# A two-layer graph kernel: second walk in steps of two columns, a ring of 16 groups in its first half, own rows reloaded, Pool program unrolled

### What does this kernel compute?

```python
# N = 6250 nodes, D = 256, E = 106250 edges sorted by dst, each node has a self loop, R = 16 relations
msg = h[edge_src] + relvectors[edge_rel]
red = segment_sum(msg, edge_dst, N)
y   = gru_cell(red, h)                       # layer 0
x1  = layernorm(x + y)

deg = segment_sum(1, src) ; deg_rsqrt = rsqrt(deg)      # layer 1, both with further self loops
msgs = (deg_rsqrt[src] * deg_rsqrt[dst])[:, None] * (x1 @ W.T)[dst]
out = layernorm(x1 + segment_sum(msgs, src, N))
```

### What was edited?

The second walk's group becomes 2 columns (104 groups, 152 steps a chunk; 608 steps in all instead of 400). The ring is still freed and filled in groups of 4 columns, but in the first two chunks it has 16 of them (64 columns): the added eight lie in `sums0`, whose copy of `x1` is no longer kept there. In its place, `g` is read back from `gdram` into `sums0` after chunk 1, and the last stage multiplies by `deg` where it multiplied `W`'s product by `deg_rsqrt`. SyncE runs 8 groups ahead of the releases in the wide half and 4 in the rest. Pool's loops are written out, with the index columns read from `tidx` and not from a copied list. The second walk's plan takes one more round, since three chunks of 152 steps fill a bank. The permutation's one-hots come every fourth step instead of every third.

```diff
-H1 = 4
+H1 = 2
+HR = 4
 S1 = 4
 RING1 = 8
+WIDE1 = 2 * RING1
+SPLIT1 = 2 * (C // CH // HR)
+SPARE = -(-RING1 * HR * D // W0)
 NG1 = G // H1
+NGR = G // HR
...
+        arena = sb("arena", [P, ahead_of + B * W0])
+        rows, sums0 = arena[:, 0:ahead_of], arena[:, ahead_of:ahead_of + B * W0]
...
@@ SyncE
+            sp.wait_ge(s_redc, SPARE)
+            sp.sem_inc(s_free[1], RING1)
+            for s in range(S):
                 released(0, free_i, NG - S + s, J)
-                sp.sem_inc(s_free[1], 2)
+                sp.sem_inc(s_free[1], RING1 // S)
...
+            for group in range(CH * NGR - RING1):
+                released(1, free1_i, group, CH * J1)
+                if group < SPLIT1 - WIDE1 + RING1 or group >= SPLIT1:
+                    sp.sem_inc(s_free[1], 1)
+                elif group == SPLIT1 - 1:
+                    for k in range(2):
+                        sp.wait_ge(s_gst[k], (NT + 1 - k) // 2 * 16)
+                        sp.sem_inc(s_go, 1)
+                if SPLIT1 <= group < SPLIT1 + NT // FG:
+                    own_again((group - SPLIT1) * FG)
...
+                if group < SPLIT1:
+                    arrived(1, group + RING1)
+                elif group >= SPLIT1 + RING1 // 2:
+                    arrived(1, group + RING1 // 2)
...
@@ Pool
-                with pool.Fori(0, turns // 4) as i:
-                    for p in range(4):
-                        issue(1, gdram[:, :], S1, H1, D, s_tix, i * 4 + (a + p), (a + p) % 4, base=half(a + p))
...
+                for grp in range(g * NGR, (g + 1) * NGR):
+                    pool.wait_ge(s_free[1], grp + 1)
+                    if grp < RING1:
+                        pool.wait_ge(s_grp[0], NG - S + 1 + grp * HR // H)
+                    else:
+                        pool.wait_ge(s_grp[1], 2 * (grp - RING1 + 1))
+                    pool.sem_inc(s_go, 1)
+                    for k in range(min(HR, COLS - grp * HR)):
+                        slot, column = grp % RING1 * HR + k, grp * HR + k
+                        place = (sums0 if grp < SPLIT1 and grp % WIDE1 < RING1 else rows)[:, slot * D:slot * D + D]
+                        pool.indirect_dma_start(
+                            place, None, gdram[:, :],
+                            bass.IndirectOffsetOnAxis(ap=tidx[:, column:column + 1], axis=0)
+                        ).then_inc(s_rows[slot], 16)
...
@@ VectorE
-                V.scalar_tensor_tensor(part, ps[:, (5, 7)[t % 2], 0:D], deg_rs[:, t:t + 1], sums0[:, t * W0:t * W0 + D],
+                V.scalar_tensor_tensor(part, sums0[:, t * W0:t * W0 + D], deg[:, t:t + 1], ps[:, (5, 7)[t % 2], 0:D],
                                        ALU.mult, ALU.add).then_inc(s_whole, 1)
...
-                    walk_second(at, at + 3 * U, permute_in(1, 0, perm1, 3, U))
+                    walk_second(at, at + 4 * U, permute_in(1, 0, perm1, 4, U))
...
@@ ScalarE
-                    act.wait_ge(s_x1, t - (U - 1))
...
-                A.activation(sums0[:, bass.ds(t * W0, D)], yc[:, m, :], ACT.Identity,
-                             scale=rs[:, bass.ds(t, 1)]).then_inc(s_x1, 1)
...
@@ PE, walk_step
-                q, stride, ring = ((H, RS, S), (H1, D, RING1))[n]
+                q, stride, ring = ((H, RS, S), (H1, D, RING1 * HR // H1))[n]
...
+                if n and wide:
+                    half = RING1 * HR // H1
+                    at = at + ((group + (half - 1)) & half) * (ahead_of // half)
```

More of the change, by code:

```diff
@@ L34 @@
 PAD_KEY = NT * P
+COLS = -(-E // P)
 REAL_P = E // C
@@ L90 @@
 EPS = 1e-5
-assert NG1 + NT - 1 == J1 and PUTS[-1][0] + PUTS[-1][1] == ROOTS[-1] and S == S1 == U and NB - THIRDS * U == 2 and WIN + 3 * U + 4 * W8 == J and BATCHES + 2 == NB and WIN % U == 0 and (J1 - (3 * THIRDS + 2) * U) % (5 * U) == 0 and not any(t % U for t in ROOTS) and NT % 2 == 1 and NT % FG == 0 and NG % (2 * S) == 0 and NG1 // S1 % 4 == 1 and C % (2 * SC) == 0 and J % U == 0 and J1 % U == 0
-assert C * P >= E and C % (S * H) == 0 and RND % U == 0 and SUB % CH == 0 and NG1 % S1 == 0 and CH * NG1 % RING1 == 0 and RING1 * H1 <= S * H and RING1 * D * H1 <= S * H * RS and G % PB == 0
+assert NG1 + NT - 1 == J1 and PUTS[-1][0] + PUTS[-1][1] == ROOTS[-1] and S == S1 == U and NB - THIRDS * U == 2 and WIN + 3 * U + 4 * W8 == J and BATCHES + 2 == NB and WIN % U == 0 and J1 > 4 * U * (THIRDS + 1) and not any(t % U for t in ROOTS) and NT % 2 == 1 and NT % FG == 0 and NG % (2 * S) == 0 and NGR // S1 % 4 == 1 and HR == 2 * H1 and C % (2 * SC) == 0 and J % U == 0 and J1 % U == 0
+assert C * P >= E and C % (S * H) == 0 and RND % U == 0 and SUB % CH == 0 and NGR % S1 == 0 and CH * NGR % RING1 == 0 and RING1 * HR <= S * H and RING1 * D * HR <= S * H * RS and 3 * J1 <= 512 and CH == 4 and G % PB == 0
 assert WIN >= NG + U and B * SUB <= 1024 and FIRST + 2 * (NT - 1) + 1 < WIN
@@ L258, in build @@
         deg_rs = sb("deg_rs", [P, NT])
-        rows = sb("rows", [P, (S * H + 1) * RS - R])
+        deg, deg_inv = sb("deg", [P, NT]), sb("deg_inv", [P, NT])
+        ahead_of = (S * H + 1) * RS - R
+        arena = sb("arena", [P, ahead_of + B * W0])
+        rows, sums0 = arena[:, 0:ahead_of], arena[:, ahead_of:ahead_of + B * W0]
         plain = KC * P
@@ L293, in build @@
         xt = sb("xt", [P, 2, D])
[L295 removed]
+        at1 = [RING1 * HR * D]
         def late(*shape, dt=F32):
@@ L316, in build @@
         joint = words16(flat[:, places + columns:places + 3 * columns], PB, 2 * G)
-        spare = [words16(onehot[:, u, H1:H, :].rearrange("p k v -> p (k v)")[:, 0:2 * G], 2, 2 * G) for u in range(U)]
+        spare = [words16(onehot[:, u, HR:H, :].rearrange("p k v -> p (k v)")[:, 0:2 * G], 2, 2 * G) for u in range(U)]
         perm1 = [(words16(flat[:, 0:places], PB, P), words16(flat[:, places:places + columns], PB, G),
@@ L366, in build @@
         s_whole = sem("s_whole")
-        s_rd, s_h, s_gev, s_x1, s_o = (sem(n) for n in ("s_rd", "s_h", "s_gev", "s_x1", "s_o"))
+        s_rd, s_h, s_gev, s_again, s_o = (sem(n) for n in ("s_rd", "s_h", "s_gev", "s_again", "s_o"))
         def counted(j):
@@ L384, in group_of, with slot1 @@
                 LAST_ROOTS[0][0] // U + k for k, (a, n) in enumerate(LAST_ROOTS) if a <= t < a + n)
+        def slot1(k, chunks=1):
+            return ps[:, 7, k * J1:(k + chunks) * J1]
         def weight_tiles():
@@ L431, in _, with arrived @@
                              a[REAL_P * C:E].rearrange("(p c) -> p c", p=1)).then_inc(s_edges, 16)
[L433 to L437, removed]
+            def arrived(n, group):
+                h = (H, HR)[n]
+                for column in range(group * h, min((group + 1) * h, COLS)):
+                    slot = column % (S * H)
+                    sp.wait_ge(s_rows[slot], (column // (S * H) + 1 + n * -(-(COLS - slot) // (S * H))) * 16)
+                sp.sem_inc(s_grp[n], 1 + n)
             def released(n, table, at, steps):
@@ L442, in released @@
                 sp.wait_ge(s_mm[n], done)
[L444 to L462, removed]
+            for group in range(S // 2):
+                arrived(0, group)
+            sp.wait_ge(s_plan_rd, 1)
+            for group in range(NG - S):
+                released(0, free_i, group, J)
+                sp.sem_inc(s_free[0], 1)
+                arrived(0, group + S // 2)
+            for group in range(NG - S // 2, NG):
+                arrived(0, group)
             for k in range(2):
@@ L466, in _, with own_again @@
                 sp.sem_inc(s_go, 1)
-            for s in range(RING1 // 2):
+            sp.wait_ge(s_redc, SPARE)
+            sp.sem_inc(s_free[1], RING1)
+            for s in range(S):
                 released(0, free_i, NG - S + s, J)
-                sp.sem_inc(s_free[1], 2)
-            first_groups(1, RING1, H1)
-            groups(1, free1_i, CH * NG1, RING1, H1, CH * J1)
+                sp.sem_inc(s_free[1], RING1 // S)
+            def own_again(t):
+                tiles = min(FG, NT - 1 - t)
+                sp.dma_start(sums0[:, t * W0:(t + tiles) * W0].rearrange("p (s w) -> p s w", w=W0)[:, :, 0:D],
+                             gdram[t * P:(t + tiles) * P, :].rearrange("(s p) d -> p s d", p=P)).then_inc(s_again, 16)
+            for group in range(RING1):
+                arrived(1, group)
+            sp.wait_ge(s_plan_rd, 2)
+            for group in range(CH * NGR - RING1):
[8 more added lines that the diff above has]
+                    own_again((group - SPLIT1) * FG)
+                if group == SPLIT1 + NT // FG:
+                    for p, z in LAST_PARTS:
+                        sp.dma_start(sums0[p:z, (NT - 1) * W0:(NT - 1) * W0 + D],
+                                     gdram[(NT - 1) * P + p:(NT - 1) * P + z, :]).then_inc(s_again, 16)
+                if group < SPLIT1:
+                    arrived(1, group + RING1)
+                elif group >= SPLIT1 + RING1 // 2:
+                    arrived(1, group + RING1 // 2)
+            for group in range(CH * NGR - RING1 // 2, CH * NGR):
```

(107 more changed lines are left out.)

67 lines of the change are left out of this document (35 added, 32 removed).

### What does the profiler show before the change?

How to read it: one execution, slowest core, us unless ns; L and a number is a source line. 1 busy time by engine, 2 the same in 40 slices (tenths; PEclk the granted TensorE clock), 3 DMA queues, 4 the chain that set the end, 5 groups by cost and what they waited for, 6 DMA issues and landing times.

```text
span 2927.3 us, 42541 instructions
## 1 busy us (share of the span) xinstructions
PE 2174.3 (74%) x9408; PEld 1580.7 (54%) x9408; DVE 1716.1 (59%) x3000; ACT 914.1 (31%) x3071; POOL 1616.8 (55%) x1763
## 2 busy tenths in 40 slices
PE   3667666677787776878887777777777787777787
PEld 2444444445465555656654555565556555555576
DVE  4365556586667664756665656555564665533456
ACT  0100000013444442433332556425570565300023
POOL 6544455455555455455554466666666666666551
PEclk7877787788888888999997889999898998888889
DMA  4233333333333233444553423222323222223223
GB/s 133 83 97 101 96 112 118 97 100 100 97 100 106 90 102 112 124 151 146 169 168 119 137 85 88 84 87 84 87 87 87 85 85 85 87 85 90 82 72 113
DMA packets 134043, 302.47 MB, mean 103 GB/s; under 512 B 31152, under 2 KB 67530, under 8 KB 133664
## 3 DMA queue, kind: packets, MB, share of 16 engines
q0 software_dynamic: 79872, 218.21, 25.7%
q10 hardware_dynamic: 43508, 71.27, 7.3%
q1 hardware_dynamic: 10444, 10.38, 1.2%
HBM read 267.74 MB, written 38.40 MB: 105 GB/s over the span
## 4 chain that ended last, share of the span: by engine, by line
PE 35%; another core or an unknown queue 18%; DVE 16%; issue 16%; DVEq 9%; ACT 4%; DMA 0%; SPq 0%; ACTq 0%
PE ps L1721 24%; DVEq L835 3%; DVE sums L886 3%; PE ps L1785 2%; DVE onehot L840 2%; PE ps L1875 2%; DVE onehot L784 1%; PE ps L1937 1%; DVEq L806 1%; PE ps L1917 1%; ACT onehot L1461 1%; DVEq L791 1%; DVEq L803 1%; DVE sums L869 1%
## 5 line engine op out<-in xcount | busy, mean ns | idle before, releaser
L1721 PE MATMUL ps<-rows,onehot 128*128 x5632 | 1491.8, 419 | 298.2 <-issue 209.1
L1721 PEld LDWEIGHTS ps<-rows,onehot 128*128 128x128 f32 x5632 | 1137.4, 207 | 590.4 <-issue 397.9
L581 POOL DMA_INDIRECT rows<-in_x_dram,ids x832 | 800.9, 963 | 608.4 <-SPq L456 364.1
L581 POOL DMA_INDIRECT rows<-gdram,ids x832 | 789.7, 949 | 476.7 <-issue 245.3
L869 DVE TENSOR_TENSOR sums<-sums,ps 128x256 f32 x400 | 167.5, 419 | 523.2 <-remote 314.1
L840 DVE SCALAR_TENSOR_TENSOR onehot<-tkey,node_p,ps 128x512 f32<-128x512 f32 x403 | 298.6, 741 | 18.8 <-issue 14.9
L886 DVE TENSOR_TENSOR sums<-ps,sums 128x800 f16<-128x800 f32 (+1 forms) x156 | 215.9, 1415 | 83.9 <-remote 73.6
L1406 ACT COPY sums<-ps 128x256 f32<-128x256 f32 x49 | 18.2, 372 | 601.1 <-PE ps L1777 301.4
L784 DVE SCALAR_TENSOR_TENSOR onehot<-tkey,node_p,ps 128x1024 f32<-128x1024 f32 x152 | 193.3, 1272 | 7.2 <-issue 4.7
L1461 ACT ACTIVATE wT<-wT,a 128x208 f16<-128x208 f16 x312 | 116.2, 454 | 257.4 <-issue 180.1
L813 DVE TENSOR_TENSOR sums<-sums,ps 128x272 f32 x152 | 66.2, 436 | 221.6 <-remote 164.9
(11 more groups left out here) (289 smaller groups left out, 2241.5 us busy)
## 6 DMA issues: line engine op xcount, KB each, us to landing
xpd<-sums ACTq DMA_DIRECT2D x48, 384.0 KB
sums<-xpd ACTq DMA_DIRECT2D x48, 384.0 KB
rows<-in_x_dram,ids POOLq DMA_INDIRECT x832
rows<-gdram,ids POOLq DMA_INDIRECT x832
xt<-in_x_dram ACTq DMA_DIRECT2D x96, 128.0 KB
gdram<-in_x_dram ACTq DMA_DIRECT2D x5, 1250.0 KB
gdram<-sums ACTq DMA_DIRECT2D x48, 128.0 KB
out_dram<-sums SPq DMA_DIRECT2D x5, 896.0 KB
```

Of the source, the lines that this page charges most:

```text
L581: pool.indirect_dma_start(rows[:, at:at + D], None, source, bass.IndirectOffsetOnAxis(ap=lists(n, p)[:, s * h + k:s * h + k + 1], axis=0)) ...
L1721: prod = M.matmul(ps[:, h, 0:width], onehot[:, u % U, k, :], rows[:, bass.ds(at + k * stride, width)], start=(k == 0), stop=(k == q - 1))
```

### What were the times without the change?

| | us |
|---|---|
| median of three runs | 2945.95 |
| lowest, highest | 2929.18, 2948.2 |
| the profiled execution, its own time | 2929.29 |
| span in the profile | 2927.3 |
| PE busy | 2174.3 (74%) |
| VectorE (DVE) busy | 1716.1 (59%) |
| Pool busy | 1616.8 (55%) |
| ScalarE (ACT) busy | 914.1 (31%) |
| mean granted TensorE clock | 0.869 |

### What did the forecast say?

Pool's gathers were to bound the second walk at 260 us a chunk, allowed as 285 to 295: 35 to 43 us less in each of four chunks, about 150 us, giving 2800 us, between 2710 and 2895.

### Did it help?

The edit cost 5.3% of the run time.

The changed kernel takes 3075.8 us (median of 10 runs, 3067.7 to 3091.8) against 2933.0 us before (10 runs, 2899.7 to 2961.4): 143 us more, a ratio of 1.053 with a 95% interval of 1.049 to 1.057. The profiled execution took 3097.8 us, 22 us above the median, so differences between the two profiles come out larger than the 143 us; its span is 3096.1 us, and the mean granted TensorE clock fell from 0.869 to 0.825.

What follows compares the result with a forecast made beforehand.

Steps and rivals of the forecast that it cites:

- sums of busy time: Second walk, per chunk: PE about 204 us, VectorE 212, Pool 260; Pool becomes the limit, a chunk taking 285 to 295 us.
- The ring of 64 columns: Start of the second walk: some 32 more gathers can run ahead, which helps the start; no size given.
- The 202 us of PE work that were to fall away: Second walk on PE: 384 fewer column products at 0.53 us each, 202 us less work, 50 us per chunk.
- Pool's 260 us: Second walk on Pool: 208 gathers a chunk at 1.25 us each need 260 us, unchanged by the change.
- The starting point: Second walk before the change: a chunk of 100 steps takes about 328 us, from 378 evictions between 1600 and 2840 us.
- VectorE's terms: Second walk on VectorE: 208 more evictions of 0.42 us, halved one-hots at 0.48 instead of 0.74 us; some 20 us more per chunk.
- the reload and the unrolled Pool program: Own rows' reload: small and off the path. Long Pool program: stalls named only in the slower case of 2965 us.
- The strongest case against the forecast: Second walk: 208 added steps cost about 1 us each, returning the 202 us, plus Pool program stalls: 2965 us; slower, chance 0.08.

### Why was the prediction wrong?

The forecast was 2800 us, 146 us faster than the 2946 us before; the kernel took 3076 us, 143 us more than the kernel before in the same set of runs.

**The step that failed** was to price a chunk by sums of busy time: PE about 204 us, VectorE about 212, Pool 260 for its 208 gathers, so Pool would set the pace and a chunk take 285 to 295 us. It took 339 to 362 us. The sum gave a step no fixed price: added steps cost PE nothing but their products. With the gathers taken out, a step of four columns took 1.73 us, all of it products, and a step of two 1.24 us, of which 0.86 was products and the rest PE's register loads, address arithmetic and waits. Two columns are less than a step costs PE's sequencer, the part that runs its register instructions and waits. So the kernel of 608 steps was 128 us slower than that of 400 even with no gathers (2629 against 2501 us, one run each; a part of this is the wide ring's, as told below).

**The main cause of the outcome is this fixed price of a step, together with the wide ring, about equal in weight.** With only the unrolled Pool program and the reload left of the change, the kernel took 2944 us. Steps of two columns added to that gave 3023 us (79 us more), the ring of 16 groups added to it 3028 us (84 us more), both 3076 us (131 us more). The step's price goes with its register instructions: with the plan from constants, which takes them out of PE, VectorE and SyncE and leaves all 608 steps, gathers and the wide ring, the kernel took 2952 us, 124 us less than the changed kernel. That plan spreads the groups evenly over the steps, which the real one does not, and what this is worth was not measured.

**The ring of 64 columns** was to help the start. It cost there and in its two chunks. It let 32 gathers run without a pause twice, beside the last GRU tiles, in which VectorE stood still for 25 and 29 us. From the walk's first gather to its first eviction it took 129 us with the ring of 16 groups and 127 with four-column steps beside it, against 87 us in both runs that had the ring of 8 put back and 89 in the kernel before: 40 us. In chunks 0 and 1 PE has 9 register instructions a step where it has 7 in chunks 2 and 3, to find the place in the wide ring. With no gathers chunk 1 took 254 us and chunk 2, of the same other work, 240 us; with gathers, putting the ring of 8 back took 24 and 6 us off chunks 0 and 1. That the address is the reason in the chunks is argued from this and was not run alone.

**The 202 us of PE work that were to fall away** (384 column products at 0.53 us) were mis-sized. The walks' products did fall, from 5632 records to 4864, but their busy time only from 1492 to 1437 us, 55 us, as a record went from 265 to 295 ns (from 263 to 319 in the second walk), with more idle time between them. In the first half of chunk 3 the granted clock was 0.84 before, 0.73 after, and 1.00 in both kernels without gathers; product records follow each other at 0.216 us at the full clock and at 0.427 us at half of it. The Trainium skill, in "TensorE: Matmul & The Clock Gate", Part 1, has these two levels as 2.4 GHz for a busy and 1.2 GHz for an idle array; the trace agrees, with 0.216 and 0.427 us for the same product.

**Pool's 260 us, by which 285 to 295 us were set for a chunk,** were not what bound it. Pool gathers at 1.25 us when it can, but during a run of gathers the other engines nearly stop, groups are not released, and Pool then waits for them. With the plan from constants the chunks still took 296 to 322 us. Over the second walk the evictions per us fell from 0.55 in the first 5 us of a run of gathers to 0.21 beyond, and in the kernel before from 0.42 to 0.18: the contention was there before, and taking all gathers of the second walk out was worth 437 us in it.

**The starting point** was read a little too high. The prediction put a chunk of the kernel before at 328 us, from 378 evictions between 1600 and 2840 us; the first of them comes at 1630 us, and the chunks took 314 to 327 us, 321 on average. With that, its own 285 to 295 us a chunk would have given 104 to 144 us and not about 150.

**What held:** VectorE's terms (0.48 us for the halved one-hot, 0.42 us for the eviction, as measured), and the reload and the unrolled Pool program as small: both together 0.4% (0.0 to 0.9%). On the latter, the Trainium skill, in "Runtime: NRT & Kernel Launch", section "Instruction fetch mechanics", has the stream of a long program refilled in blocks of 16 KiB and mostly hidden. The trace bears out the block size for one of the two instruction queues, with 98 packets in q8 for 1.61 MB (99 before); those of q14 are of 8 KiB, and there were 147 of them (120 before). No more than the 0.9% can be a cost of the stream.

**The strongest case against the forecast**, a fixed cost of about 1 us for each of 208 added steps (2965 us), named the mechanism and was given too little weight. It was also sized too low: it let the added steps little more than give back the 202 us, and it put no cost on the ring.

**Open:** why register instructions, signals and whole steps slow down late in a run of gathers. In the run of 1561 to 1600 us the product records of a first-walk step end at 1570.5 us, yet VectorE and SyncE both pass their waits for its signal only at 1597.7 us. A gather paced by pauses was not tried. That the length of a run, and not the traffic, is the cause rests on the position of the slow steps within it and on one window: from 1560 to 1602 us PE was busy 29 us beside 28 gathers with pauses (ring of 8, 136 GB/s) and 13 us beside 32 without (ring of 16, 120 GB/s).

### What carries over to other kernels?

Before cutting a loop's step in half, compare the work that is left in a step with the price of its registers and waits: an engine whose products were just full at 1.73 us a step is bound by its sequencer at 1.24 us, and the halves then cost more than the whole (2.48 against 1.73 us). Read that price from a stretch where nothing else runs, and from the idle time put down to "issue". A deeper prefetch ring can let the gathers run longer without a pause where it fills, and this can cost the other engines more than the early data brings; its place has also to be worked out in each step.

### What did the runs show of the hardware?

- PE's load of a step's word into a register takes 306 ns in the median and its address arithmetic 151 ns; in the first half of chunk 3 they never exceed 316 and 151 ns with no gathers, and beside gathers they reach 726 and 1394 ns. The medians (306 and 308 ns for the load) do not show it.
- One gather of 128 rows of 1 KB costs Pool 0.95 us and 0.30 us to the next. Beyond the first 5 us of gathers one after another the steps of PE and VectorE come at a lower rate: 0.17 evictions per us after 0.79 in the first part of chunk 3, 0.21 after 0.55 over the whole walk. In one such run with the plan from constants the last gather began at 2653.3 us, and from 2656.7 us PE made ten steps without a gap.
- With the plan from constants a step in this run took 5.7 us, against 0.9 us for its four product records at the full clock.
